# Query and key weights as one transfer, and another split of the zero products at the start

### What is the reference?

```python
def _L0_xattn_ref(teacher_logits, teacher_features, Wq, bq, Wk, bk):
    query = einsum('bnc,dc->bnd', teacher_features, Wq) + bq
    key = einsum('bnc,dc->bnd', teacher_features, Wk) + bk
    energy = einsum('bnd,bmd->bnm', query, key)
    attention = softmax(energy, axis=-1)
    return einsum('bln,bmn->blm', teacher_logits, attention)

def _L0_ffn_ref(x, w1, w2, w3):          # _bitlinear: activations rounded to 8 bits in groups
    h = silu(_bitlinear(x, w1)) * _bitlinear(x, w2)   # of 64, weights sign(w) * mean(|w|)
    return _bitlinear(h, w3)

x = x + _L0_xattn_ref(_layernorm(x), ctx_1024, Wq, bq, Wk, bk)
x = x + _L0_ffn_ref(_layernorm(x), w1, w2, w3)
```

### What was edited?

The two weight tensors with their bias columns become one tensor of 128 partitions by 2 by 257 floats, so a partition's row is 2056 bytes where it was twice 1028, and one transfer brings both. TensorE waits once, for this transfer, ahead of the first key product. The zero products in front go from 9 to 13; those between the context blocks from 3 to 1. The readers of the weights and biases take the matching slice of the new tile.

```diff
@@ -41,7 +41,7 @@
 UNITS = [(0, 0), (0, 1), (0, 2), (1, 0), (1, 1), (1, 2), (0, 3), (1, 3)]
 NU = len(UNITS)
 HID = 4
-WARM = 9
+WARM = 13
 GATE, UP = 0, 1
 HI, LO = 0, 1
 
@@ -62,8 +62,7 @@
     x_in = nc.dram_tensor("x_rows", [P, RT, N], F32, kind="ExternalInput").ap()
     xt_in = nc.dram_tensor("x_t", [P, RT, NT, P], F32, kind="ExternalInput").ap()
     ctx_in = nc.dram_tensor("ctx_t", [CT, P, N], F32, kind="ExternalInput").ap()
-    wk_in = nc.dram_tensor("wk_b", [P, CT * D + 1], F32, kind="ExternalInput").ap()
-    wq_in = nc.dram_tensor("wq_b", [P, CT * D + 1], F32, kind="ExternalInput").ap()
+    w_qk_in = nc.dram_tensor("w_qk_b", [P, 2, CT * D + 1], F32, kind="ExternalInput").ap()
     w_in = nc.dram_tensor("w_t", [NW, P, WCOLS], F32, kind="ExternalInput").ap()
     out = nc.dram_tensor("out", [RT, P, M], F32, kind="ExternalOutput").ap()
 
@@ -98,8 +97,7 @@
 
 
         early = ExitStack()
-        wkb = sb("wkb", [P, CT * D + 1], at=early)
-        wqb = sb("wqb", [P, CT * D + 1], at=early)
+        w_qk = sb("w_qk", [P, 2, CT * D + 1], at=early)
         ctxt = sb("ctxt", [P, CT, N], at=early)
         kt = sb("kt", [P, N], at=early)
         qt = sb("qt", [P, 2, HALF], at=early)
@@ -150,7 +148,7 @@
 
         LAST_BANK = [bank[1], bank[2]]
 
-        wk_loaded, wq_loaded = sem("wk_loaded"), sem("wq_loaded")
+        w_qk_loaded = sem("w_qk_loaded")
         x_loaded, xt_loaded = sem("x_loaded"), sem("xt_loaded")
         ctx_loaded = [sem(f"ctx{c}_loaded") for c in range(CT)]
         raw_loaded = [sem(f"raw{s}_loaded") for s in range(RING)]
@@ -228,8 +226,7 @@
 
         @block.sync
         def _(sp):
-            sp.dma_start(wkb[:], wk_in).then_inc(wk_loaded, 16)
-            sp.dma_start(wqb[:], wq_in).then_inc(wq_loaded, 16)
+            sp.dma_start(w_qk[:], w_qk_in).then_inc(w_qk_loaded, 16)
 
             def load_weights(j):
                 if j >= RING:
@@ -305,12 +302,12 @@
 
             def take_keys(c):
                 pe.wait_ge(ctx_loaded[c], 16)
-                mm = nc.tensor.matmul(K_BANK[:], wkb[:, c * D:(c + 1) * D], ctxt[:, c, :], start=(c == 0), stop=(c == CT - 1))
+                mm = nc.tensor.matmul(K_BANK[:], w_qk[:, 0, c * D:(c + 1) * D], ctxt[:, c, :], start=(c == 0), stop=(c == CT - 1))
                 if c == CT - 1:
                     mm.then_inc(k_done, 1)
 
             def take_queries(c, h):
-                mm = nc.tensor.matmul(Q_BANK[h][:, 0:HALF], wqb[:, c * D:(c + 1) * D], ctxt[:, c, h * HALF:(h + 1) * HALF],
+                mm = nc.tensor.matmul(Q_BANK[h][:, 0:HALF], w_qk[:, 1, c * D:(c + 1) * D], ctxt[:, c, h * HALF:(h + 1) * HALF],
                                       start=(c == 0), stop=(c == CT - 1))
                 if c == CT - 1:
                     mm.then_inc(q_done, 1)
@@ -439,12 +436,11 @@
             pe.wait_ge(warm_ready, 1)
             keep_warm(WARM, bank[7])
 
-            pe.wait_ge(wk_loaded, 16)
+            pe.wait_ge(w_qk_loaded, 16)
             take_keys(0)
-            pe.wait_ge(wq_loaded, 16)
             take_queries(0, 0)
             take_queries(0, 1)
-            keep_warm(3, bank[7])
+            keep_warm(1, bank[7])
             take_keys(1)
             take_queries(1, 0)
             keep_warm(1, bank[7])
@@ -585,7 +581,7 @@
                     hid_turned, u + 1).then_inc(hid_hi_done, 1)
 
             def store_queries(h):
-                nc.scalar.activation(qt[:, h, :], Q_BANK[h][:, 0:HALF], ACT.Identity, bias=wqb[:, CT * D:])._wait_ge(
+                nc.scalar.activation(qt[:, h, :], Q_BANK[h][:, 0:HALF], ACT.Identity, bias=w_qk[:, 1, CT * D:])._wait_ge(
                     q_done, h + 1).then_inc(q_ready[h], 1)
 
             act.dma_start(ctxt[:, 0, :], ctx_in[0]).then_inc(ctx_loaded[0], 16)
@@ -850,7 +846,7 @@
 
             nc.vector.memset(warm[:], 0.0).then_inc(warm_ready, 1)
 
-            nc.vector.tensor_scalar(kt[:], K_BANK[:], wkb[:, CT * D:], None, ALU.add)._wait_ge(k_done, 1).then_inc(k_ready, 1)
+            nc.vector.tensor_scalar(kt[:], K_BANK[:], w_qk[:, 0, CT * D:], None, ALU.add)._wait_ge(k_done, 1).then_inc(k_ready, 1)
             take_max(0)
             take_max(1)
             invert(0)
@@ -1021,7 +1017,7 @@
     x = np.asarray(x)
     ctx = np.asarray(ctx_1024)
     w_t = np.concatenate([chunks_of_up(L0_ffn_w1), chunks_of_up(L0_ffn_w2), chunks_of_down(L0_ffn_w3)])
-    wk_b, wq_b = with_bias(L0_xattn_Wk, L0_xattn_bk), with_bias(L0_xattn_Wq, L0_xattn_bq)
+    w_qk = np.ascontiguousarray(np.stack([with_bias(L0_xattn_Wk, L0_xattn_bk), with_bias(L0_xattn_Wq, L0_xattn_bq)], axis=1))
     per_batch = CORES // B
     in_maps = []
     for core in range(CORES):
@@ -1031,7 +1027,7 @@
             "x_rows": np.ascontiguousarray(rows.reshape(RT, P, N).transpose(1, 0, 2)),
             "x_t": np.ascontiguousarray(rows.reshape(RT, P, NT, P).transpose(3, 0, 2, 1)),
             "ctx_t": np.ascontiguousarray(ctx[b].T.reshape(CT, P, N)),
-            "wk_b": wk_b, "wq_b": wq_b, "w_t": w_t,
+            "w_qk_b": w_qk, "w_t": w_t,
         })
     res = run_bass_kernel_spmd(build_program(), in_maps, core_ids=list(range(CORES)))
     out = np.concatenate([res.results[core]["out"].reshape(ROWS, M) for core in range(CORES)])
```

### What did one profiled run look like?

One profiled execution on the slowest core, in us unless ns is written; L12 is line 12 of the kernel. 1 busy time (PEld: TensorE's weight loads), 2 busy tenths in 40 slices (PEclk: granted clock), 3 DMA queues, 4 the chain that ended last, 5 costly groups with the idle time before them and its releaser, 6 DMA issues.

```text
span 78.9 us, 1331 instructions; the slowest of 8 cores (77.7 to 78.9 us)
## 1 busy us (share of the span) xinstructions
PE 73.7 (93%) x370; PEld 53.4 (68%) x370; DVE 60.1 (76%) x149; ACT 55.3 (70%) x72; POOL 7.0 (9%) x18
## 2 busy tenths in 40 slices
PE   2999999999997899999999999999999999999960
PEld 2991875589984648647475655775885888788850
DVE  0000035899999999996999999789999999973860
ACT  0600053699999999999999799699899998204100
POOL 4000000558520030000000000000000000000000
PEclk9999999999999999999999999999999999999999
DMA  0799999999999999138999999920000000000043
GB/s 0 202 160 283 316 320 332 295 336 361 332 316 345 328 328 349 62 62 349 332 224 303 303 341 303 332 120 0 0 0 8 0 0 0 0 4 0 0 137 129
DMA packets 3174, 15.02 MB, mean 190 GB/s; under 512 B 352, under 2 KB 1120, under 8 KB 1632
## 3 DMA queue, kind: packets, MB, share of 16 engines
q1 hardware_dynamic: 2880, 14.42, 56.9%
q10 hardware_dynamic: 288, 0.52, 2.8%
HBM read 14.42 MB, written 0.52 MB: 189 GB/s over the span
## 4 chain that ended last, share of the span: by engine, by line
PE 84%; DMA 7%; DVE 3%; issue 1%; SPq 0%; DVEq 0%
PE bank L389 38%; PE bank L432 17%; DMA wqb<-wq_b 7%; PE bank L344 7%; PE bank L402 4%; PE bank L322 4%; PE bank L304 3%; PE bank L313 3%; PE bank L328 2%; PE bank L416 2%; PE bank L368 1%; PE bank L308 1%; PE bank L360 1%; DVE xs L848 1%; DVE xs L705 1%
## 5 line engine op out<-in xcount | busy, mean ns | idle before, releaser
L548 ACT ACTIVATE sign<-raw 128x1024 fp32r<-128x1024 f32 (+1 forms) x16 | 23.4, 1483 | 0.1
L389 PE MATMUL bank<-sign,in_lo 128*128 128x512 f32 x64 | 18.1, 420 | 0.0
L389 PE MATMUL bank<-sign,in_hi 128*128 128x512 bf16 x64 | 16.0, 388 | 0.0
L389 PEld LDWEIGHTS bank<-sign,in_lo 128*128 128x128 f32 x64 | 11.7, 188 | 3.0
L389 PEld LDWEIGHTS bank<-sign,in_hi 128*128 128x128 f16 x64 | 5.7, 98 | 7.6 <-issue 1.6
L653 DVE TENSOR_REDUCE abs_sums<-raw 128x1 f32<-128x1024 f32 (+1 forms) x6 | 10.2, 1744 | 0.0
L304 PEld LDWEIGHTS bank<-warm 128*128 128x128 f32 x40 | 7.5, 254 | 3.0 <-issue 2.9
L304 PE MATMUL bank<-warm 128*128 128x128 f32 x40 | 7.9, 344 | 1.5 <-DVE warm L851 1.5
L558 ACT ACTIVATE sign<-raw 128x2048 fp32r<-128x2048 f32 (+1 forms) x5 | 7.9, 1571 | 0.8 <-DMA raw<-w_t 0.8
L584 ACT CAST hid_hi<-bank 128x512 fp32r<-128x512 f32 x8 | 4.7, 585 | 5.0 <-PE bank L402 5.0
L432 PE MATMUL bank<-sign,hid_lo 128*128 128x512 f32 x28 | 8.0, 407 | 0.0
(11 more groups left out here) (77 smaller groups left out, 100.9 us busy)
## 6 DMA issues: line engine op xcount, KB each, us to landing
raw<-w_t SPq DMA_DIRECT2D x12, 1024.0 KB, 13.6
ctxt<-ctx_t ACTq DMA_DIRECT2D x2, 256.0 KB, 4.9
xt<-x_t SPq DMA_DIRECT2D x1, 512.0 KB, 7.6
xs<-x_rows SPq DMA_DIRECT2D x1, 512.0 KB, 8.7
out<-xs SPq DMA_DIRECT2D x4, 128.0 KB, 1.8
wkb<-wk_b SPq DMA_DIRECT2D x1, 128.5 KB, 3.4
wqb<-wq_b SPq DMA_DIRECT2D x1, 128.5 KB, 5.9
```

The lines of the kernel that those rows point to most:

```text
L389: mm = nc.tensor.matmul(PROJ_BANK[(u, y)][:], (in_hi, in_lo)[part][:, t, k, :], upper_halves(signs) if part == HI else signs, start=(k == ...
L548: nc.scalar.activation(sign[j][:, cols_of(j, h)], raw[j % RING][:, cols_of(j, h)], ACT.Sign)._wait_ge(raw_loaded[j % RING], 16 * (j // RIN ...
```

### How fast was the old version?

| what | value |
|---|---|
| time, median of 3 runs | 80.52 us (80.5 to 80.81) |
| profiled execution | 80.45 us |
| span of its slowest core (core 0) | 78.9 us |
| spans of cores 0 to 7 | 78.9, 78.5, 78.4, 78.0, 77.7, 78.8, 78.5, 78.8 us |
| TensorE (PE) busy | 73.7 us, 93% of the span |
| VectorE (DVE) busy | 60.1 us, 76% |
| ScalarE (ACT) busy | 55.3 us, 70% |
| chain that ended last | PE 84%, DMA wqb 7%, DVE 3% |
| key weights, issue to landing | 3.4 us, 128.5 KB |
| query weights, issue to landing | 5.9 us, 128.5 KB |

### What happened to the run time?

Run time went up by 1.6%.

The changed kernel took 81.65 and 82.34 us in two executions against 80.66 us before (median); the ratio is 1.0165, 95% interval 1.0096 to 1.0234. On another chip it took 81.71 us (median of 4), ratio 1.0157, interval 1.0107 to 1.0208.

What follows compares the result with a forecast made beforehand. The prediction took TensorE's order of work as the bound: zero products to 7.52 us plus 1.94 us start the second block at 9.46 us, 0.1 us later than on core 0 before, giving 80.6 us, range 80.2 to 81.05 us.

Steps and rivals of the forecast that it cites:

- the second block starts at 7.52 + 1.94 = 9.46 us: Start of second context block: zero products end at 7.52 us, then key product 0.86, queries 0.86, one zero product 0.22.
- The joint transfer lands by about 6.5 to 7.2 us, ahead of the end of the zero products, so the wait and the restart go away.: Before the first key product: both weight tensors land by 6.5 to 7.2 us, zero products end at 7.52 us.
- Longer rows bring both tensors in sooner.: Early weight loading: short rows keep DMA engines fully busy for 177 GB/s, against 320 later; longer rows should land sooner.
- The moved zero products are even, half a key product paid by two products fewer.: Between context blocks: two fewer zero products (0.45 us) pay for half the key product now after the wait.
- Everything behind moves as a block.: After the second block's start: all later work shifts together, so the slowest core gets about 0.1 us longer.
- the slower side: Whole kernel's time: chance 0.26 for slower, 0.54 for within 0.5%, 0.2 for faster.
- the longer zero products: In front: 26 zero records end at 7.52 us, so the second block starts 0.1 us later than on core 0 before.

### Why was the prediction wrong?

The forecast was 80.6 us, 0.1 us more than before, and the changed kernel took about 1.6% more than the kernel before, some 1.3 us. It counted TensorE's own work up to the second key product and put the wait for context block 1 at nothing. **The main cause is context block 1.** The single weight transfer leaves its queue free 0.5 us earlier, so the 512 KB of transposed x is issued at 1.49 us, level with context block 1 on the other queue (1.50 us), instead of at 1.98 us behind it. Block 1 then takes 7.1 to 9.4 us to land, where it took 5.2 to 6.4 us. The second key product waits for it, on the slowest core for 1.1 us, and starts at 10.99 us; the latest core of before started it at 9.35 us. With x in the changed kernel held back to 1.93 us and nothing else altered, the latest core at full clock started it at 9.79 us, and the spans of such cores were at most 79.4 us in the profiled execution instead of 80.8. That is 1.2 of the 1.64 us. Counted to the end of the second key product (12.09, 10.65 and 10.21 us on these three cores) it is 1.44 of 1.88 us, as a key product behind a wait takes 1.10 us and not 0.86. It is shown by starts and spans of cores; a comparable time of the whole kernel with this repair could not be had.

Two things limit this. The late block makes the kernel longer only by the cores whose first context block is late as well: where that one came within 4.1 us of its issue, the second key product started at 8.72 to 8.99 us. And the early x acts together with the joint transfer ahead of it: in the kernel before, with its two weight transfers, context block 1 was held back to 1.92 us, level with x, and on seven of eight cores it landed as before; the kernel took 81.06 us, ratio 1.0054.

Point by point:

- *"the second block starts at 7.52 + 1.94 = 9.46 us"* This is the step that failed. The sum took TensorE's own work up to the second key product and left out what else that product waits for, context block 1; the description of the kernel before, too, named only the two waits ahead of it. In the kernel before the block landed at 6.7 to 7.9 us on the clock of the span, 1.5 us ahead of its use on the slowest core and 0.7 us on the tightest (core 3), so no chain of waits named it. As a sum of TensorE's work it was good for the latest core: with only the zero products changed, the second block started at 8.26 to 9.44 us. There two of its terms made up for each other, 5.88 us of zero products against 6.04 in the sum and 0.99 us of key product against 0.86. The zero products are no part of the loss.
- *The joint transfer lands by about 6.5 to 7.2 us, ahead of the end of the zero products, so the wait and the restart go away.* The joint tile landed at 4.5 to 7.0 us, so it did come before the zero products ended at 7.2 us on the slowest core. But the restart did not go away there: the first context block came in at 7.5 us, and TensorE waited 0.4 us for it. That block's landing was left out of the sum as well. This leaves about 0.4 us of the loss, by the run with x held back: 9.79 us against 9.35.
- *Longer rows bring both tensors in sooner.* They may: one transfer of 128 rows of 2056 bytes took 3.4 to 5.9 us to land, and one of 256 rows of 1028 bytes 3.7 to 6.7 us, in one profiled execution each. For the outcome they do not matter: with the shorter rows the kernel took 82.45 us, ratio 1.0248, and block 1 was as late. What both have is a single weight transfer, and a single issue, ahead of x.
- *The moved zero products are even, half a key product paid by two products fewer.* They do better than that beside the joint transfer. With that transfer alone, nine products in front, the kernel took 82.57 us, ratio 1.0261. On its slowest cores TensorE idled for 1 us behind them, still at its slower pace, and stayed at it (a key product of 2.04 us instead of 0.86). With thirteen that was not seen, and the ratio is lower by 0.01; the two ratios come from different series of runs and their intervals overlap, so this gain is likely and not shown.
- *"Everything behind moves as a block."* This held. On the slowest core the second block came 1.64 us later than on the slowest core of before, and the span was 1.9 us longer.

The range (80.2 to 81.05 us) missed because its strongest way to a longer time was missing: a transfer moved up in one queue at the cost of a transfer in another. That the forecast leaned to the slower side was luck: its reason, the longer zero products, cost nothing.

What is not settled: how the DMA engines choose between two queues whose transfers start within 0.05 us, and what the single weight transfer adds to it. Turns by rows and turns by whole transfers were both tried and both fell. A count of packets in the traces goes with the delay: when the first row of x moved, 37 to 102 of the 256 context rows had landed in the changed kernel and with the joint transfer alone, and 155 to 198 in the kernel before. The Trainium skill, "DMA: Bandwidth & Descriptors", section "Issuing engines are not separate DMA queues", says that transfers of different issuing engines run on the same DMA engines and interleave; the traces agree, as holding x back by 0.44 us on one queue brought the other queue's block in 4.2 to 6.5 us after its issue instead of 7.1 to 9.4. Nor is it settled why the first transfers come in late on some cores (below).

### What carries over to other kernels?

A merged transfer does not only save an issue: everything behind it in its queue starts one issue earlier, and what it then meets on the other queue can be what the critical engine needs next. Here that cost 1.6% of the time. Before summing the engine's work, list every load that the next waits name, with its landing time and its slack, also those that no chain of waits shows, and ask which of them loses its head start. A filler product in front is worth the idle time that it covers, and more where it carries TensorE past its slow first microseconds: look at how long the first real products take before removing or adding one.

### What did the runs show of the hardware?

- Two queues share the DMA engines, and behind one joint transfer a small shift of issue weighs more than the length of rows: with a 512 KB transfer issued 0.44 us later, a 256 KB block on the other queue landed 4.2 to 6.5 us after its issue instead of 7.1 to 9.4. Behind two weight transfers the block was not harmed on seven of eight cores, though issued only 0.05 us ahead of the other transfer.
- One core of a neighbouring pair can be slow in its first transfers while the other is not. Rates of cores 0 and 1 in the changed kernel, from 3.00 to 4.40 us (columns as in the earlier trace rows), where the kernel before had 338 and 361 GB/s (the first block is core 0):

```profile
3.00:4.40 1.40, 1.40 (x9) 1.40 (x9) 0.00 (x0) 0.27 (x1) 0.00 (x0) 1.00 1.03 384
```

```profile
3.00:4.40 1.40, 1.40 (x9) 1.40 (x9) 0.00 (x0) 0.27 (x1) 0.00 (x0) 1.00 0.82 236
```

  The joint tile landed after 3.4 us on core 0 and after 5.9 us on core 1. Context block 0 differed by 0.7 to 2.9 us between the two cores of a pair in the changed kernel, and by 0.1 to 1.2 us in the kernel before. Each run with one joint transfer had such cores. The cause was not tried.
- Idle time early in the kernel can cost TensorE pace as well. Behind nine zero products at the slower pace and 0.95 to 1.05 us of idle time it stayed slow on three cores: 2.04 or 2.05 us for a key product that takes 0.86 us later. The column of the granted clock says 1.00 in these stretches, so the pace has to be read from durations. It is not idle time alone: with x and the large weights held back behind context block 1, idle times of 1.19 and 1.25 us behind nine such products were followed by key products of 1.10 us. Where TensorE had already reached its full pace and then idled 2.40 us (core 2, with the joint tile brought in two transfers of 64 partitions), the column shows the fall, to 0.50 (columns as in the earlier trace rows):

```profile
8.70:10.70 2.00, 2.00 (x3) 0.97 (x4) 0.00 (x0) 0.00 (x0) 0.00 (x0) 0.50 0.99 338
```

  An idle time of 1.33 us behind thirteen zero products did no harm (the key product took 1.10 us). The durations fit the two levels, 1.2 and 2.4 GHz, that the Trainium skill names in "TensorE: Matmul & The Clock Gate", Part 1.
